# Linear attention and a ternary feed-forward on one core: the query stage pipelined over tiles, with small matmuls set on parts of the array

## The chip, the core and the metric

The kernel runs on one core of one Trainium2 chip. The metric is the time of one execution on the device in microseconds (us), the median of several runs. The profile and the trace are of one profiled execution of its own.

## What is computed

The input x is 4 x 2048 tokens of 512 features. After a layer norm it goes two ways, and the two results are joined:

```python
xn = _layernorm(x)                                # 4 x 2048 x 512
q, k, v = split(xn @ w_qkv.T)                     # 16 heads of 32
f(y) = exp(y @ rf.T / 8 - norm(y))                # 64 features a head
kv   = einsum('bhnf,bhnd->bhfd', f(k), v)         # 64 x 32 a head, over all 2048 tokens
den  = einsum('bhnf,bhf->bhn', f(q), f(k).sum(axis=2))
s = (f(q) @ kv / (den + 1e-6)) @ w_out.T + b_out
h = layernorm(gelu(xn @ ternary(W_fc).T)) * ln_w + ln_b
x + s * silu(h @ ternary(W_proj).T)
```

## The kernel before

The program is written by hand for each engine, with counting semaphores; the order on an engine is the order of the code. Tokens are taken in tiles of 512, four of them a batch (TB = 4), in sub-tiles of 128 (SUB = 4). The 512 columns of q are four groups of 128 (KD = 4), each of four heads; two heads are a pair (PAIRS = 8). Activations are held as a high and a low float16 part, so a projection of 512 x 128 is twelve matmuls of 512 columns.

The work of a batch is three stages. The **key stage** runs `kv_tile` for four tiles: project k and v (`project_T`, `project_v`), sums of squares for the norms (`square_sums`), key features of each sub-tile (`k_features`; VectorE subtracts the norm, ScalarE takes the exponential), and `kv_sums`, which adds v^T f(k) over the tokens in float32. A column of ones beside v gives the sums of the keys. The **query stage** runs `q_tile` four times; the **feed-forward stage** runs `ffn_tile` four times. Between the batches the key stage of the next follows the last `ffn_tile`.

`row` on each engine writes the order of the query and feed-forward stages. On TensorE the query stage of a tile is: projections of q, the output projection of the tile before (`out_project`, four times twelve matmuls), `square_sums`, `norms_T` (transposes of the norms), then a loop over the eight pairs: `q_feature` (three matmuls) and `minus_norm` (one), and `attend`, one float32 matmul that gives numerators in the upper half of a bank and denominators in the lower half. One projection group of the next tile is placed before the last `attend`.

`attend` waits for the exponential on ScalarE (`exp_q`), and, since two banks are used in turn, for `numerators` (VectorE) and `denominators` (ScalarE) of two pairs before. For each two pairs VectorE makes `reciprocals` (32 x 32 block transposes and a reciprocal), GpSimd multiplies and rounds (`attention_high`), and VectorE forms the low part (`attention_low`), whose result `attT` the output projection reads. Norms come from VectorE (`sums_out`, `roots`, `norm_rows`, `norms_out`); `split_low` and `square_low` of VectorE, `split_high` of ScalarE and `square_high` of GpSimd take a projection apart. `out_rows` (VectorE) stores the output projection. SyncE starts the loads and stores of the feed-forward stage after the last `attend` of a batch.

Of the kernel before, what the change touches and what calls it, by code (L numbers as in the profile page):

```python
# [53 lines left out]
VC = 65  # L54
# [13 lines left out]
def setup_constants():  # L68

    ident = np.eye(P, dtype=np.float32)  # L70
    sel = np.zeros((P, PAIRS * P), np.float32)
    for part in range(2):
        for h in range(HEADS):
            sel[part * HEADS + h, h * NF:(h + 1) * NF] = 1.0
    heads = np.zeros((P, 2 * KD), np.float32)
    for p in range(P):
        heads[p, p // DH] = 1.0
        heads[p, KD + p // DH] = 1.0 / SQ_LIFT
    pick = np.zeros((6, 2 * P), np.float32)
    pick[0:3, 0:P] = 1.0  # L80
    pick[3:6, P:] = 1.0
    return {"c_ident": ident, "c_sel": sel, "c_heads": heads, "c_pick": pick}


def build_program(nc, x, w_qkv, w_out, b_out, rf, w_fc, ln_w, ln_b, w_proj, c_ident, c_sel, c_heads, c_pick, out):
# [4 lines left out]
    with ExitStack() as ctx:  # L90
# [31 lines left out]
        def at(off, n, dt=F32):  # L122
# [7 lines left out]
        vv = at(R + 8192, SUB * PAIRS * VC).rearrange("p (s h c) -> p s h c", s=SUB, c=VC)  # L130
        qp = at(R, 2 * TOK).rearrange("p (a n) -> p a n", a=2)
        dn = at(R + 4096, 2 * TOK).rearrange("p (a n) -> p a n", a=2)
        dT = at(R + 8192, TOK)
        at32 = at(R + 10240, 2 * TOK).rearrange("p (a n) -> p a n", a=2)
        rT = at(R + 14336, SUB * 4)
        gh = at(R + 8192, 2 * TOK, F16).rearrange("p (a n) -> p a n", a=2)
        gl = at(R + 10240, 2 * TOK, F16).rearrange("p (a n) -> p a n", a=2)
# [13 lines left out]
        attT = xat[:, :, :].bitcast(F16).rearrange("p (a b) n -> p a (b n)", a=2).rearrange(  # L151
            "p a (g n) -> p a g n", g=KD)
# [53 lines left out]
        kvbank = ps[0:2]  # L206
        attbank = ps[0:2]
# [3 lines left out]
        tbank = ps[7]  # L211
        down = [ps[0], ps[1], ps[3], ps[4]]
# [25 lines left out]
        pe_att, a_dn, v_num = sem("pe_att"), sem("a_dn"), sem("v_num")  # L238
        v_dt, v_rt, v_rr, g_mul, g_ah, v_al = (sem("v_dt"), sem("v_rt"), sem("v_rr"), sem("g_mul"), sem("g_ah"),
                                               sem("v_al"))  # L240
# [8 lines left out]
        xr_in, o_out = sem("xr_in"), sem("o_out")  # L249
        sp_own, a_own, g_own, v_own = sem("sp_own"), sem("a_own"), sem("g_own"), sem("v_own")  # L250
# [11 lines left out]
        PU, FU = 64, 66  # L262

# [4 lines left out]
        def _(sp):  # L268
# [40 lines left out]
            def row(b, last):  # L309
                sp.wait_ge(pe_att, 32 * b + 32 + 2)  # L310
# [32 lines left out]
        def _(pe):  # L343
# [83 lines left out]
            def kv_sums(n, u, s):  # L427
# [10 lines left out]
            def out_project(u, n, s):  # L438
                pe.wait_ge(v_al, 4 * n + 4)
                pe.wait_ge(p_free, u + s + 1)  # L440
                for i, (wa, xa) in enumerate(((0, 0), (1, 0), (0, 1))):
                    for g in range(KD):
                        ins = mm(proj[s % 2][:, :], attT[:, xa, g, s * P:(s + 1) * P], wo[:, wa, g, :],
# [11 lines left out]
            def q_feature(f, p):  # L455
                pe.wait_ge(f_free, f + p + 1)
                o = feat[p % 2][:, :]
                c0 = (p % 2) * P
                mm(o, rfb[:, 0, c0:c0 + P], qkT[:, 0, p // 2, :], True, False)
                mm(o, rfb[:, 0, c0:c0 + P], qkT[:, 1, p // 2, :], False, False)  # L460
                mm(o, rfb[:, 1, c0:c0 + P], qkT[:, 0, p // 2, :], False, False)

            def minus_norm(p):
                mm(feat[p % 2][:, :], nsel[:, p, :], nrmT[:, :], False, True).then_inc(f_full, 1)

            def attend(n, f, p):
                pe.wait_ge(f_free, f + p + 1 + 2)
                pe.wait_ge(v_num, 8 * n + p + 1)
                pe.wait_ge(a_dn, 8 * n + p + 1)
                mm(attbank[p % 2][:, :], kvb[:, p, :], qp[:, p % 2, :], True, True).then_inc(pe_att, 1)  # L470

            def q_tile(b, t, n, u, f, off, noff, first):

                if first:

                    for j in range(2):
                        project_T(u, off, 0, (j,))
                        pe.wait_ge(v_kva, 8 * b + 8)
                        pe.wait_ge(f_free, f - 2 + j + 1)
                        for p in range(4):  # L480
                            c0 = (4 * j + p) * P
                            ins = nc.tensor.transpose(feat[j][:, p * 66:p * 66 + VC], kvs[0:VC, c0:c0 + P],
                                                      ident32[0:VC, 0:VC])
                        ins.then_inc(f_full, 1)
                    project_T(u, off, 0, (2, 3))
                    project_T(u + 4, noff, 0, (0,))
                else:
                    project_T(u, off, 0, (1, 2, 3))
                    for s in (0, 1):
                        out_project(u + 4, n - 1, s)  # L490
                square_sums(32 * b + 4 * t + 16, 8 * b + t + 4)
                if first:
                    pe.wait_ge(f_free, f + 2)
                    q_feature(f, 0)
                    q_feature(f, 1)
                    norms_T(n, b)
                    pe.wait_ge(v_nt, n + 1 + 1)
                    minus_norm(0)
                    minus_norm(1)
                else:  # L500
                    for s in (2, 3):
                        out_project(u + 4, n - 1, s)
                    norms_T(n, b)
                    q_feature(f, 0)
                    pe.wait_ge(v_nt, n + 1 + 1)
                    minus_norm(0)
                    q_feature(f, 1)
                    minus_norm(1)
                for p in range(PAIRS):
                    if p == PAIRS - 1 and not first:  # L510

                        if noff is not None:
                            project_T(u + 8, noff, 0, (0,))
                        else:
                            pe.wait_ge(f_free, f + PAIRS - 1 + 2)
                            up(snap(pe, 16 * b * TB), snap(pe, ((b * TB) % SLOTS) * XS), 0, 0)
                    attend(n, f, p)
                    if p + 2 < PAIRS:
                        q_feature(f, p + 2)
                        minus_norm(p + 2)  # L520
# [81 lines left out]
            def row(b, last):  # L602

                n0 = snap(pe, b * TB)
                q_tile(b, 0, n0, snap(pe, b * PU + 32), snap(pe, b * FU + 34), snap(pe, (n0 % SLOTS) * XS),
                       snap(pe, ((n0 + 1) % SLOTS) * XS), True)
                with pe.Fori(1, TB - 1) as t:
                    n = snap(pe, b * TB + t)
# [332 lines left out]
        def _(dve):  # L941
# [252 lines left out]
            def q_tile(b, t, n, u, f, first, last):  # L1194
# [3 lines left out]
                if first:  # L1198
                    clear_blocks(b)
# [287 lines left out]
```

## Time and profile before

| what | value |
|---|---|
| median of 3 runs | 2269.01 us (2267.38 to 2270.5) |
| the profiled execution | 2272.84 us, its span 2271.0 us |
| TensorE busy | 2108.2 us, 93% of the span |
| VectorE busy | 1622.4 us, 71% |
| ScalarE busy | 1006.4 us, 44% |
| GpSimd busy | 581.4 us, 26% |
| mean granted clock of TensorE | 0.977 |

The span runs from the first to the last instruction; the 1.84 us by which the execution is longer lie around it. A matmul's recorded duration goes to a modelled end, so consecutive matmuls overlap in the records; how fast they follow one another is read from the distance of their starts. In rows of the timeline consecutive instructions of one kind are merged into one row with their count. An engine's idle time stands in brackets with what ended it.

### The profile page before, as it was taken

The page shows a single profiled execution, that of the slowest core. Times are in us where ns is not written, and L with a number is a line of the kernel's source. Part 1 is how long each engine was busy: PE and PEld are TensorE (multiplying, and loading weights), DVE is VectorE, ACT ScalarE, POOL GpSimd, SP SyncE. Part 2 cuts the span into 40 slices and gives each one's busy share as a digit, 9 for nine tenths or more (in the row PEclk, how much of TensorE's full clock was granted, in tenths as well). Part 3 has the DMA queues.
Part 4 walks back from the last instruction along what each step waited for, and adds up shares of the span by engine and source line. Part 5 has one row for each costly group of instructions (what it writes and reads, how often), then busy time and mean ns, then how long its engine had stood idle before and what let it go on. Part 6 is the DMA issues. An engine that isn't in the chain of part 4 may idle for free. (4 is left out here: it accounts for less than half of the span.)

```text
span 2271.0 us, 38840 instructions
## 1 busy us (share of the span) xinstructions
PE 2108.2 (93%) x11672; PEld 1055.9 (46%) x11672; DVE 1622.4 (71%) x2898; ACT 1006.4 (44%) x1680; POOL 581.4 (26%) x562
## 2 busy tenths in 40 slices
PE   3898899999999899999989989999998998999995
PEld 2564344444456534344446634344445663444442
DVE  6777675688776576578886656658887666766888
ACT  3352343555533243455543333445553333345553
POOL 3322231022252232112243322302224322310223
PEclk9999999999999999999999989999999999999998
DMA  4130000011111000001101000000111000000111
GB/s 164 57 112 1 1 0 10 0 56 37 38 48 37 2 1 0 10 14 58 39 31 53 18 2 0 10 0 24 55 39 60 19 19 1 0 10 1 37 38 65
DMA packets 33391, 66.31 MB, mean 29 GB/s; under 512 B 3190, under 2 KB 3324, under 8 KB 32764
## 3 DMA queue, kind: packets, MB, share of 16 engines
q1 hardware_dynamic: 33276, 64.89, 8.4%
q8 instruction: 59, 0.97, 0.2%
q14 instruction: 56, 0.46, 0.1%
HBM read 48.10 MB, written 16.78 MB: 29 GB/s over the span
## 5 line engine op out<-in xcount | busy, mean ns | idle before, releaser
L649 ACT ACTIVATE arena<-bank 128x512 f32<-128x512 f32 (+2 forms) x640 | 369.4, 595 | 430.3 <-PE bank L345 399.3
L345 PE MATMUL bank<-xT,wfc 128*128 (+1 forms) x2048 | 488.2, 382 | 11.8 <-ACT arena L649 11.8
L345 PE MATMUL bank<-wpj,arena 128*128 (+1 forms) x2048 | 488.7, 381 | 9.5 <-DVE arena L1236 7.5
L345 PE MATMUL bank<-xT,wqkv 128*128 (+1 forms) x1536 | 353.3, 388 | 14.0 <-issue 9.8
L345 PEld LDWEIGHTS bank<-xT,wfc 128*128 (+1 forms) x2048 | 200.3, 98 | 258.2 <-ACT arena L649 14.3
L345 PEld LDWEIGHTS bank<-wpj,arena 128*128 128x128 f16 x2048 | 196.5, 98 | 263.8 <-ACT xat L649 20.4
L649 ACT ACTIVATE arena<-arena,wn 128x512 f16<-128x512 f32 x256 | 184.8, 722 | 289.2 <-PE bank L345 285.8
L1236 DVE SCALAR_TENSOR_TENSOR arena<-arena,wn 128x512 f16<-128x512 f32 x256 | 209.2, 817 | 138.6 <-ACT arena L649 131.9
L345 PEld LDWEIGHTS bank<-xT,wqkv 128*128 128x128 f16 x1536 | 151.0, 100 | 210.0 <-issue 44.1
L1245 DVE TENSOR_TENSOR arena<-arena 128x512 f32<-128x512 f32 x240 | 212.3, 884 | 0.0
L869 POOL TENSOR_TENSOR xat<-xat,S (+1 forms) x63 | 96.6, 1534 | 424.0 <-DVE xat L1290 424.0
L846 POOL TENSOR_TENSOR arena<-arena 128x512 f32<-128x512 f32 x64 | 85.6, 1338 | 392.4 <-DVE arena L1188 392.4
L345 PE MATMUL bank<-wqkv,xT 128*128 128x512 f16 x768 | 173.5, 383 | 4.0 <-DVE arena L1118 4.0
L1248 DVE TENSOR_TENSOR arena<-arena 128x512 f32<-128x512 f32 x240 | 176.9, 737 | 0.0
L649 ACT ACTIVATE arena<-bank,sc 128x512 f32<-128x512 f32 x128 | 87.5, 687 | 200.2 <-PE bank L345 200.0
L345 PE MATMUL bank<-wo,xat 128*128 128x512 f16 x768 | 170.4, 379 | 1.1 <-DVE arena L1077 0.4
L649 ACT ACTIVATE arena<-arena,sc 128x512 f32<-128x512 f32 x128 | 85.4, 714 | 189.1 <-DVE arena L1124 189.0
L1077 DVE SCALAR_TENSOR_TENSOR arena<-bank,arena 128x512 f16<-128x512 f32 x128 | 88.4, 691 | 108.5 <-ACT arena L649 107.7
L345 PE MATMUL bank<-arena,kvb 128*128 128x512 f32 x256 | 140.8, 632 | 22.8 <-DVE arena L1178 14.9
L649 ACT ACTIVATE arena<-arena 128x512 f32<-128x512 f32 x256 | 156.9, 613 | 0.0
L838 POOL TENSOR_SCALAR arena<-arena 128x512 f16<-128x512 f32 x128 | 89.5, 699 | 177.4 <-ACT arena L649 162.9
L1178 DVE COPY arena<-bank 64x512 f32<-64x512 f32 x128 | 85.7, 669 | 60.7 <-PE bank L345 59.2
(149 smaller groups left out, 2425.8 us busy)
## 6 DMA issues: line engine op xcount, KB each, us to landing
S<-in_L_attn_x SPq DMA_DIRECT2D x17, 1024.0 KB, 5.3
kvb<-in_L_attn_x SPq DMA_DIRECT2D x64, 256.0 KB, 2.7
out<-xat SPq DMA_DIRECT2D x64, 256.0 KB, 2.0
S<-in_L_attn_w_qkv SPq DMA_DIRECT2D x3, 1024.0 KB, 7.8
S<-in_L_ffn_W_fc SPq DMA_DIRECT2D x3, 1024.0 KB, 4.7
S<-in_L_ffn_W_proj SPq DMA_DIRECT2D x3, 1024.0 KB, 8.4
xat<-in_L_attn_w_out SPq DMA_DIRECT2D x1, 1024.0 KB, 12.1
xat<-in_L_ffn_W_fc SPq DMA_DIRECT2D x1, 1024.0 KB, 4.8
```

Of the source, the lines that this page charges most:

```text
L345: return nc.tensor.matmul(o, lhsT, rhs, start=start, stop=stop, skip_group_check=True, **kw)
L649: return nc.scalar.activation(o, i, f, **kw)
L838: g.tensor_scalar(sqh[:, gg, :], sqL[:, gg % 2, :], 1.0 / SQ_LIFT, 0.0, ALU.mult, ALU.add).then_inc(g_sqh, 1)
L846: g.tensor_tensor(a, a, dn[:, gg % 2, :], ALU.mult).then_inc(g_mul, 1)
L869: g.tensor_tensor(y, y, S[:, ds((e % 16) * D, D)], ALU.mult).then_inc(g_us, 1)
L1077: v.scalar_tensor_tensor(qkT[:, 1, g, :], proj[g % 2][:, :], QK_DOWN, qkT[:, 0, g, :], ALU.mult, ALU.subtract).then_inc(p_free, 1)
L1178: v.tensor_copy(at32[h:h + 64, (p // 2) % 2, :], attbank[p % 2][0:64, :]).then_inc(v_num, 1)
L1236: v.scalar_tensor_tensor(gl[:, i, :], gbuf[:, i, :], wn[:, ds(j, 1)], gh[:, i, :], ALU.mult, ALU.subtract).then_inc(v_gl, 1)
L1245: v.tensor_tensor(accg, accg, gbuf[:, i, :], ALU.add).then_inc(v_accg, 1)
L1248: v.tensor_tensor(accs, accs, gsq[:, i, :], ALU.add).then_inc(v_accs, 1)
```

## The change

- **Features in 64-row tiles.** `q_features` and `minus_norms` replace `q_feature` and `minus_norm`. The two pairs of a group take the rows 0 to 63 and 64 to 127 of the array, each contracting over its own 64 partitions, into two banks. The selector `nsel` and the norms are laid out twice for that.
- **Attention sums in 64-column tiles.** `attend` now handles the four heads of a group: two matmuls of 64 output columns for denominators, two for numerators, the two of each kind in the two column halves of the array. The numerators of a group then stand in 128 partitions of one bank. VectorE multiplies them with the reciprocals straight from the bank (`numerators`); ScalarE rounds (`attention_high`). GpSimd has no part in it any more, and `denominators` is called four times a tile instead of eight.
- **Order.** The four tiles are written out. `q_start` does the first tile's projection and norms. In `q_tile` a projection group of the next tile stands ahead of each group's features and sums. The output projection of a tile follows in the next tile's end (in the last tile it takes the place of the projections). `attT` exists twice, in turns.
- **Key sums per head.** `kv_sums` does sixteen matmuls of 33 x 64 instead of eight of 65 x 128, even heads in column tile 0 and odd heads in column tile 64 of one bank.
- The four first steps of the feed-forward stage (`up`) stand together behind the query stage; `gh` and `gl` lie elsewhere in the arena; TensorE raises a semaphore of its own (`settle`) ahead of tiled matmuls.

```diff
-                for p in range(PAIRS):
-                    ins = mm(kvbank[p // 4][0:VC, (p % 4) * P:(p % 4 + 1) * P], vv[:, s, p, :],
-                             kp[:, s % 2, p * P:(p + 1) * P], s == 0 and p % 4 == 0, s == SUB - 1)
+                for h in range(HEADS):
+                    r = 64 * (h % 2)
+                    ins = mm(kvbank[r:r + VC, (h // 2) * NF:(h // 2 + 1) * NF], vv[:, s, h, :],
+                             kp[:, s % 2, h * NF:(h + 1) * NF], s == 0 and h < 2, s == SUB - 1)
...
+            def q_features(f, d):
+                pe.wait_ge(f_free, f + 2 * d + 2)
+                settle(pe, pe_own)
+                for k, (wa, xa) in enumerate(((0, 0), (0, 1), (1, 0))):
+                    for h in range(2):
+                        r = slice(64 * h, 64 * h + 64)
+                        mm(feat[h][:, :], rfb[r, wa, h * P:(h + 1) * P], qkT[r, xa, d, :], k == 0, False)
+
+            def minus_norms(d):
+                for h in range(2):
+                    r = slice(64 * h, 64 * h + 64)
+                    mm(feat[h][:, :], nsel[r, 2 * d + h, :], nrmT[r, :], False, True).then_inc(f_full, 1)
+
+            def attend(q4, f, d):
+                pe.wait_ge(f_free, f + 2 * d + 4)
+                pe.wait_ge(a_dn, q4 + 1)
+                pe.wait_ge(v_num, q4 + 1)
+                settle(pe, pe_own)
+                for part, bank, done in ((1, denbank, pe_den), (0, numbank, pe_att)):
+                    for h in range(2):
+                        ins = mm(bank[d % 2][64 * h:64 * h + 64, :], kvb[:, 2 * d + h, 64 * part:64 * part + 64],
+                                 qp[:, 2 * (d % 2) + h, :], True, True)
+                    ins.then_inc(done, 1)
...
+            def q_tile(b, t, noff):
...
+                def fill(d):
+                    if t < TB - 1:
+                        project_T(snap(pe, b * PU + PI[t + 1]), noff, 0, (d,))
+                    else:
+                        out_project(b, TB - 2, d)
+
+                q_features(f, 0)
+                pe.wait_ge(v_nt, n + 1 + 1)
+                settle(pe, pe_own)
+                minus_norms(0)
+                for d in range(KD):
+                    if d < KD - 1:
+                        fill(d)
+                        q_features(f, d + 1)
+                        minus_norms(d + 1)
+                        attend(q4 + d, f, d)
+                    else:
+                        fill(d)
+                        attend(q4 + d, f, d)
+                if t < TB - 1:
+                    if t:
+                        out_project(b, t - 1, 0)
+                    pe.wait_ge(a_dn, q4 + 4 + 2)
+                    square_sums(32 * b + 4 * t + 20, 8 * b + t + 5)
+                    if t:
+                        out_project(b, t - 1, 1)
+                        out_project(b, t - 1, 2)
+                    norms_T(n + 1, b)
+                    if t:
+                        out_project(b, t - 1, 3)
...
+            def denominators(q4, d):
+                act.wait_ge(pe_den, q4 + 1)
+                act.wait_ge(v_num, q4 + 1)
+                A(dn[:, d % 2, :], denbank[d % 2][:, :], ACT.Copy, bias=DEN_EPS).then_inc(a_dn, 1)
...
+            def numerators(q4, d):
+                dve.wait_ge(pe_att, q4 + 1 + 2)
+                dve.wait_ge(v_rr, q4 + 1)
+                v.tensor_tensor(at32[:, d % 2, :], numbank[d % 2][:, :], dn[:, d % 2, :], ALU.mult).then_inc(v_num, 1)
```

The order on TensorE in the middle of a query tile. In both lists `wqkv` and `wo` are the projections' weights, `rfb` the random features, `nsel` the norm selector, `kvb` the attention's sums. Before, ahead of and in the loop over pairs:

```order
L345 MATMUL bank<-heads,arena 128x4 x32
...
L345 MATMUL bank<-wo,xat 128x512 x12
...
L452 MATMUL bank<-ident,nrm 128x128 x4
...
L345 MATMUL bank<-arena,kvb 128x512
L345 MATMUL bank<-arena,rfb 128x512 x3
L345 MATMUL bank<-nrmT,nsel 128x512
```

After the change, in tile 1:

```order
L347 MATMUL bank<-xT,wqkv 128x512 x12
...
L347 MATMUL bank<-arena,rfb 128x512 x6
L347 MATMUL bank<-nrmT,nsel 128x512 x2
L347 MATMUL bank<-arena,kvb 64x512 x4
...
L347 MATMUL bank<-wo,S 128x512 x12
...
L347 MATMUL bank<-heads,arena 128x4 x32
```

A whole projection group now stands between one group's sums and the next group's features, and the output projection has moved behind the last sums.

The order on VectorE at the end of a tile (`ssb` to `rsb` are the norms, `S` the stored output projection, the copy to `nrmT` releases the norm matmuls). Before, the norms come ahead of the loop over pairs:

```order
L1088 TENSOR_SCALAR ssb<-bank 128x64
L1098 TENSOR_SCALAR rt_t<-ssb 128x64
...
L1145 TENSOR_SCALAR nrm<-rsb 128x4x16
L1147 SCALAR_TENSOR_TENSOR nrm<-rsb,nrm 128x4x16
...
L1172 SCALAR_TENSOR_TENSOR S<-bank,sc,bo_h 128x512
...
L1152 COPY nrmT<-bank 128x512
```

After the change:

```order
L1171 RECIPROCAL arena<-arena 128x16
L1173 STREAM_TRANSPOSE arena<-arena 128x512
...
L1162 SCALAR_TENSOR_TENSOR S<-bank,sc,bo_h 128x512
...
L1075 TENSOR_SCALAR ssb<-bank 128x64
...
L1137 SCALAR_TENSOR_TENSOR nrm<-rsb,nrm 128x4x16 x2
...
L1178 TENSOR_TENSOR arena<-bank,arena 128x512
...
L1143 COPY nrmT<-bank 128x512
```

The next tile's norms now stand behind the reciprocals of the last group, and the last group's numerators between them and the copy.

## Rows read from the trace of the kernel before

**Rows 1.** The page: busy time of the engines, and the granted clock in 40 slices
```profile
PE 2108.2 (93%) x11672; PEld 1055.9 (46%) x11672; DVE 1622.4 (71%) x2898; ACT 1006.4 (44%) x1680; POOL 581.4 (26%) x562
...
PEclk9999999999999999999999989999999999999998
```

**Rows 2.** Stretches of TensorE: from:to, length, busy (count), granted clock, DMA share, GB/s
```profile
763.19:937.34 174.15, 160.59 (x761) 0.96 0.01 4
...
783.00:790.00 7.00, 5.85 (x14) 0.53 0.00 0
...
841.82:879.39 37.57, 36.67 (x182) 1.00 0.00 0
...
689.69:725.33 35.64, 35.64 (x275) 1.00 0.09 29
```

**Rows 3.** Timeline of TensorE, loop over pairs: start, length, instruction, count, idle before
```profile
867.08 1.02 PE L345 MATMUL bank<-arena,kvb 128*128 128x512 f32 x2
867.94 0.81 PE L345 MATMUL bank<-arena,rfb 128*128 128x512 f16 x3
...
868.80 1.02 PE L345 MATMUL bank<-arena,kvb 128*128 128x512 f32 x2
...
872.63 1.12 PE L345 MATMUL bank<-arena,kvb 128*128 128x512 f32 x2 [0.22 <-DVE arena L1178]
```

**Rows 4.** Timeline of TensorE, start of the query stage of the second batch
```profile
763.19 2.76 PE L345 MATMUL bank<-xT,wqkv 128*128 x12 [2.08 <-issue]
...
768.87 7.93 PE L345 MATMUL bank<-xT,wqkv 128*128 x36
777.41 0.95 PE L345 MATMUL bank<-heads,arena 128*128 128x4 f16 x32 [0.61 <-DVE arena L1083]
778.23 1.46 PE L345 MATMUL bank<-arena,rfb 128*128 128x512 f16 x6
782.74 0.58 PE L452 MATMUL bank<-ident,nrm 128*128 128x128 f16 x4 [3.06 <-DVE nrm L1147]
783.85 1.03 PE L345 MATMUL bank<-nrmT,nsel 128*128 128x512 f16 x2 [0.52 <-DVE nrmT L1152]
```

**Rows 5.** Timeline of TensorE, end of the same query stage
```profile
916.63 1.89 PE L345 MATMUL bank<-xT,wfc 128*128 x8
921.83 5.31 PE L345 MATMUL bank<-xT,wfc 128*128 x16 [3.31 <-ACT arena L649]
926.98 10.52 PE L345 MATMUL bank<-wo,xat 128*128 128x512 f16 x48
937.34 3.77 PE L345 MATMUL bank<-wpj,arena 128*128 128x512 bf16 x16
```

**Rows 6.** Timeline of TensorE, key stage: key features and key sums
```profile
638.15 1.60 PE L345 MATMUL bank<-rfb,arena 128*128 128x256 f16 x12 [3.67 <-DVE arena L1124]
...
714.82 1.91 PE L345 MATMUL bank<-arena 128*65 128x128 f32 x16
716.57 1.47 PE L345 MATMUL bank<-rfb,arena 128*128 128x256 f16 x12
```

**Rows 7.** Groups by line of that query stage: busy, mean ns | idle before
```profile
L345 PE MATMUL bank<-wo,xat 128*128 128x512 f16 x192 | 42.6, 379 | 0.2
...
L649 ACT ACTIVATE arena<-bank,sc 128x512 f32<-128x512 f32 x32 | 21.9, 687 | 50.1 <-PE bank L345 50.1
...
L1083 DVE SCALAR_TENSOR_TENSOR arena<-arena 128x512 f16<-128x512 f16 x16 | 12.0, 769 | 0.0
...
L1184 DVE STREAM_TRANSPOSE arena<-arena 128x512 f32<-128x512 f32 x16 | 11.3, 709 | 0.4
...
L1077 DVE SCALAR_TENSOR_TENSOR arena<-bank,arena 128x512 f16<-128x512 f32 x16 | 11.0, 690 | 7.6 <-ACT arena L649 7.5
L1192 DVE TENSOR_TENSOR xat<-arena,xat 128x512 f16<-128x512 f32 x16 | 10.9, 682 | 17.2 <-POOL xat L849 17.2
...
L1186 DVE RECIPROCAL arena<-arena 128x16 f32<-128x16 f32 x16 | 4.1, 254 | 0.6
```

More of the change, by code:

```diff
@@ L53 @@
 LN_EPS = 1e-5
-VC = 65
+VC = DH + 1
 GAMMA_EPS = 1e-6
@@ L73, in setup_constants @@
         for h in range(HEADS):
-            sel[part * HEADS + h, h * NF:(h + 1) * NF] = 1.0
+            for half in range(2):
+                sel[64 * half + part * HEADS + h, h * NF:(h + 1) * NF] = 1.0
     heads = np.zeros((P, 2 * KD), np.float32)
@@ L466, in attend @@
[L466 to L520, printed above, removed]
@@ L1201, in q_tile, with q_start @@
+            def q_start(b):
+                u, f, h4 = snap(dve, b * PU + PI[0]), snap(dve, b * FU + 34), snap(dve, 32 * b + 16)
+                r = snap(dve, 8 * b + 4)
+                clear_blocks(b)
+                for g in range(KD):
                     split_low(u, h4, g)
-                    if first and g < 2:
+                    if g < 2:
                         kv_blocks(b, f, g)
@@ L1219, in q_tile @@
-                norms_out(n)
-                if not first:
-                    out_rows(u + 4, toff, 3)
-                un = snap(dve, u + (4 if first else 8))
-                for p in range(PAIRS):
-                    numerators(n, p)
-                    if p == PAIRS - 1 and not last:
-                        split_low(un, h4 + 4, 0)
-                    if p % 2:
-                        reciprocals(n, p // 2)
-                    if p % 2 == 0 and 0 < p < PAIRS - 2:
-                        attention_low(n, p // 2 - 1)
@@ L1231, in q_tile, with fill @@
-                attention_low(n, 2)
+                norm_rows(4 * b, r)
+                norms_out(4 * b)
+            def q_tile(b, t):
+                q4, h4, r = snap(dve, 16 * b + 4 * t), snap(dve, 32 * b + 20 + 4 * t), snap(dve, 8 * b + 5 + t)
+                n = snap(dve, 4 * b + t)
+                last = t == TB - 1
+                def fill(d):
+                    if last:
+                        out_rows(b, t - 1, d)
+                    else:
+                        split_low(snap(dve, b * PU + PI[t + 1]), h4, d)
+                        square_low(h4, d)
+                fill(0)
+                for d in range(KD - 1):
+                    reciprocals(q4 + d, d)
+                    numerators(q4 + d, d)
+                    fill(d + 1)
+                    attention_low(q4 + d, t, d)
+                reciprocals(q4 + 3, 3)
+                if last:
+                    numerators(q4 + 3, 3)
+                    return
+                if t:
+                    out_rows(b, t - 1, 0)
+                sums_out(r)
+                roots(r)
+                norm_rows(n + 1, r)
+                if t:
+                    out_rows(b, t - 1, 1)
+                numerators(q4 + 3, 3)
+                norms_out(n + 1)
+                attention_low(q4 + 3, t, 3)
+                if t:
+                    out_rows(b, t - 1, 2)
+                    out_rows(b, t - 1, 3)
```

276 lines of the change are left out of this document (121 added, 155 removed).

## The prediction

> **What bounds the kernel now.** The page comes first: TensorE is busy 93% of the span, VectorE 71%, the rest under half, and the granted clock is full in nearly every slice [rows 1]. So time is won by giving TensorE less to do or fewer waits. The stretches place the two stages that the change touches: the query stage of a batch takes 174.15 us, a middle tile of it 37.57 us at full clock with little idle time, and a steady tile of the key stage 35.64 us with none at all [rows 2]. In the timeline the reader is to look at the starts: 48 matmuls of 512 columns take 937.34 - 926.98 = 10.36 us, 0.216 us each, so a projection group of twelve costs 2.59 us [rows 5]. A float32 matmul of 512 columns is two recorded halves and takes 867.94 - 867.08 = 0.86 us, 0.43 us a half; three feature matmuls and one of the norm take 868.80 - 867.94 = 0.86 us [rows 3]. Sums of squares take 0.82 us [rows 4], the key sums of a sub-tile 716.57 - 714.82 = 1.75 us for sixteen halves [rows 6].
>
> A middle query tile is thus 10.36 (projections) + 10.36 (output projection) + 0.82 + 0.22 (four transposes) + 6.9 (features of eight pairs) + 6.9 (sums of eight pairs) = 35.5 us of matmuls, and 2.1 us of waits. At the stage's start TensorE waits for norms (3.06 and 0.52 us) [rows 4], after which the clock is 0.53 for 7 us [rows 2]; at its end it waits 3.31 us for ScalarE [rows 5].
>
> **Features.** A group of two pairs has eight matmuls of 0.216 us, 1.73 us, as before. In two row halves with separate banks the two pairs may run side by side: 0.86 us. Bounds 0.86 and 1.73; no row of before shows two matmuls at once. I take 0.86, since the matmuls alternate between the halves and share neither rows nor bank. That takes 0.86 x 16 = 13.8 us off a batch.
>
> **Attention sums.** A group had two float32 matmuls, 1.72 us. It now has four, each as long, because a matmul's time goes by its streamed columns, not by its outputs (a half of the key sums, 65 outputs and 128 columns, takes 0.109 us [rows 6], a quarter of 0.43): 1.72 us if the two column halves run fully side by side, 3.44 us in turn. Between them lies the order. If starts keep program order and a second half waits for the first half of its own columns, only the second half of one matmul lies beside the first half of the next: five half-slots for four matmuls, 5 x 0.43 = 2.15 us. I take that. So this part gains nothing: it loses 0.43 us a group, and pays only by giving 128-partition results to the other engines.
>
> The Trainium skill, "TensorE: Matmul & The Clock Gate", Part 3, says that matmuls on different tiles overlap but start and end strictly in program order, and reports 2.38 times for three column tiles; by it the 2.15 us would hold. No row here shows it.
>
> **Change of the array's division.** The order goes from whole array to 64-row tiles, to 64-column tiles and back in each group: 13 changes a tile, 52 a batch, and six in each key tile. The rows of before have none. Lowest cost 0. Highest: the new division waits until the last matmul has left, 0.379 recorded - 0.216 spacing = 0.16 us [rows 3, 5, 7], and weights are then loaded with nothing to cover them, 1.12 - 1.02 = 0.10 us as after a wait [rows 3]: 0.26 us. I take 0.15 us, a little over the middle, 7.8 us a batch: the tail seems hard to avoid, the load not.
>
> **The rest of the query stage.** VectorE has for a group two block transposes and a reciprocal (2 x 0.71 + 0.25), the numerators (as the low part, 0.68), `split_low` 0.69, `square_low` 0.77 and `attention_low` 0.68 [rows 7]: 4.5 us beside TensorE's 2.59 + 0.86 + 2.15 = 5.6 us, so it stays hidden. ScalarE has two exponentials of 0.69 [rows 7] and four such operations, about 4 us; the exponentials have a group's sums and a projection as cover, over 4 us. GpSimd's multiplication goes to VectorE, in a fused step.
>
> What is late next is the norms, which now wait for the last reciprocals. In the middle tiles the output projection of the tile before covers them (10.36 us against 3.3 + 4.5). Tile 0 has none: counted from its last sums, the low part and reciprocals end at 3.3 us, the norm chain takes 4.1 (before, 4.5 lie between 778.23 and 782.74 with the latencies [rows 4]), transposes, numerators and copy 1.25: 8.65 us until the next tile's norm matmul, a new gap of some 7 us idle.
>
> A batch then is: start to the first norm matmul 20.9 us (783.85 - 763.19, and one VectorE operation more; the next tile's projection that left was no bound, as the squares were waited for [rows 4]); tile 0 with 0.2 + 10.36 + 3 x 0.86 + 4 x 2.15 = 21.8; low clock after the gap 2.5, as in the 7 us at 0.53 [rows 2]; tile 0's end 8.65, low clock again 2.0; tiles 1 and 2 with 10.36 + 10.36 + 0.82 + 0.22 + 3.45 + 8.6 + 0.1 = 33.9 each; tile 3 21.8; end 17.5 (four `up` 6.9, a wait of 0.2, 10.36), where the 3.31 us wait is gone as ScalarE no longer stands behind the last reciprocals. Sum 163.0, with the divisions 170.8: 174.15 - 170.8 = 3.35 us a batch, 13.4 us in four.
>
> **Key sums.** Thirty-two halves of 64 columns, each half as long as before: 0.9 us staggered (17 x 0.053), 1.75 us in turn; loads of weights are twice as many. Thirty-two pairs of load and matmul went through in 0.82 us in the sums of squares [rows 4], so 0.9 is near that limit; I take 1.1 us. Four sub-tiles gain 2.6 us, less 0.3 for the last exponential, then uncovered, less 6 x 0.15: 1.4 us a tile. Of sixteen tiles eleven run without such waits; the others stand behind VectorE (3.67 us in one [rows 6]) and get nothing. 11 x 1.4 = 15.4 us.
>
> **The sum.** 13.4 + 15.4 = 28.8 us off the profiled 2272.84 us gives 2244.0. That execution lies 3.83 us over the median of 2269.01, so the forecast is **2240 us**.
>
> **Rivals.** *Cheap changes, full overlap* (chance 0.17): sums 1.72 us, a change free, key sums 0.9 us. A batch 156.1 us, 4 x 18.05 = 72.2, and 11 x 3.1 = 34.1: **2163 us**. For it: matmuls of one division follow without a gap [rows 3]; against it: nothing shows that a new division may overlap the old.
>
> *Each change drains* (0.12): 0.26 us. A batch 163.0 + 13.5 = 176.5, 9.4 us lost in four; key tiles 2.6 - 0.3 - 1.56 = 0.74, 8.1 won: **2270 us**, no change. For it: 0.16 us of a matmul lie behind its columns [rows 5, 7]. The Trainium skill, "TensorEngine Tiling", Tiling Modes, Key Properties, says that changing the tiling mode drains TensorE; by that rule this rival would hold, and whether a drain costs all of 0.26 us no row here shows.
>
> *Float32 column tiles run in turn* (0.22), the other side: four matmuls of 0.86 us are 3.44 us a group, 20.6 us a batch more: 191.4 us, 4 x 17.25 = 69 lost, and key tiles lose 0.9 x 11 = 9.9: **2348 us**, slower. It decides from some 2.6 us a group on, where the forecast's 28.8 us (0.45 x 64 groups) are used up. For it: a float32 matmul is already split in halves that run one behind the other [rows 3]. Against it: the column halves have different weights and outputs.
>
> *No overlap at all* (0.06): row halves in turn too, 13.8 us a batch more: **2403 us**. The change would then not do what it is laid out for.
>
> **How the numbers follow.** The forecast has 0.43; its own range is 2204 (changes at 0.05 us, key sums 0.9) to 2281 us (0.25, 1.4). A change of 0.2%, 4.5 us, is about what a measurement of this kernel tells from none. Faster: 0.40 of the forecast, 0.17 and 0.02 of the draining case, 0.59; within it 0.02 and 0.05, 0.07; slower 0.01, 0.05, 0.22 and 0.06, 0.34. The range of 8 in 10 reaches from 2165 to 2350 us: it takes in the column tiles in turn, and leaves out the lowest part of the full overlap and the case without any.
>
> **What would show it.** Starts of `arena,kvb` to the next group's first matmul: 2.15 us, not 3.44; `arena,rfb` with `nsel` 0.86 us a group; between a projection's last start and the next division 0.15 us over the spacing; `kv_sums` near 1.1 us; in each batch a gap of some 7 us behind tile 0, and none of 3.31 us before the third `up`. Wrong would be a VectorE that TensorE waits for inside the groups, or a batch's query stage over 174 us.

## The result and the profile after

The changed kernel takes **2210.14 us** in the median (2209.42 to 2211.69, four runs) against 2268.22 us before (2267.38 to 2270.5, four runs): ratio 0.9743, 95% interval 0.9727 to 0.9758, so 58 us faster. The forecast was 2240 us, 28.8 us faster; the range of 2165 to 2350 us holds the result, and the gain is twice the one forecast. The profiled execution takes 2209.42 us, 63.4 us less than the one before; the stages below are those of the two profiled executions and add up to that.

The page of the changed kernel, busy time of the engines and the granted clock in 40 slices (before: [rows 1]):

```profile
PE 2029.7 (92%) x12984; PEld 964.0 (44%) x12984; DVE 1585.2 (72%) x2834; ACT 985.1 (45%) x1680; POOL 442.0 (20%) x434
...
PEclk9999899999999899999999989999999998999998
```

TensorE has 1312 matmul instructions more and 78.5 us less busy time. GpSimd falls from 26% to 20%; VectorE stays at the same share. Where the time went is read from the starts of the stages on TensorE (first projection of the query stage, first and last `down_step`):

| stretch, us | before | after | won |
|---|---|---|---|
| query stage, batch 1 | 175.59 | 162.62 | 12.97 |
| query stage, batch 2 | 174.15 | 162.71 | 11.44 |
| query stage, batch 3 | 175.83 | 162.67 | 13.16 |
| query stage, batch 4 | 169.80 | 159.89 | 9.91 |
| last `down_step` to the query stage, batches 2, 3, 4 | 158.86, 157.65, 156.59 | 153.76, 153.82, 150.03 | 15.5 together |
| first key stage, four feed-forward stages | | | 0.5 together |

The query stages give 47.5 us, forecast 13.4; the key stages 15.5, forecast 15.4. So the miss lies in the query stage alone. Stretches of the changed kernel: from:to, length, busy time of each engine (count), granted clock, DMA share, GB/s. They are the query stage of the second batch, seven microseconds behind its first norms, a middle tile, and a steady key tile (before: [rows 2]):

```profile
744.76:907.47 162.71, 149.17 (x832) 58.19 (x833) 100.66 (x206) 59.02 (x104) 9.88 (x16) 0.94 0.02 4
768.21:775.21 7.00, 7.00 (x30) 2.27 (x28) 0.81 (x2) 3.31 (x6) 0.62 (x1) 0.73 0.00 0
835.10:868.72 33.62, 33.62 (x198) 13.17 (x196) 23.80 (x50) 13.21 (x24) 2.47 (x4) 1.00 0.00 1
707.71:740.96 33.25, 33.05 (x336) 20.40 (x336) 23.21 (x51) 12.50 (x20) 11.15 (x13) 1.00 0.00 0
```

The middle tile, 37.57 us before, has no idle time left and the full clock: 33.62 us is what TensorE needs. The timeline of one group in it, TensorE (before: [rows 3]):

```profile
838.11 0.82 PE L347 MATMUL bank<-arena,rfb 64*128 64x512 f16 x6
838.76 0.38 PE L347 MATMUL bank<-nrmT,nsel 64*128 64x512 f16 x2
839.07 1.94 PE L347 MATMUL bank<-arena,kvb 128*64 128x512 f32 x8
840.94 2.76 PE L347 MATMUL bank<-xT,wqkv 128*128 x12
843.64 0.82 PE L347 MATMUL bank<-arena,rfb 64*128 64x512 f16 x6
```

Starts are to be subtracted. Six feature matmuls take 0.65 us, three times the 0.216 us of one: two run at a time. Two norm matmuls take 839.07 - 838.76 = 0.31, one slot of 0.216 and 0.09 to 0.10 for the change to column halves. The projection takes 2.70 instead of 2.59, again 0.11 over. The sums take 1.87: four half-slots of 0.43 are 1.72, a change 0.10, and 0.05 remain (the first slot is a little longer). So the sums themselves are **1.77 us**, not 2.15. Looked at one by one, the eight halves start in pairs, at 839.07 (and 0.01 later), 839.55, 839.98 and 840.41.

Start of the stage, end of tile 0, and the key sums (before: [rows 4, 6]):

```profile
740.00 1.09 PE L347 MATMUL bank<-arena 128*33 128x64 f32 x32 [0.20 <-ACT arena L653]
744.76 4.41 PE L347 MATMUL bank<-xT,wqkv 128*128 x12 [3.67 <-issue]
...
761.11 0.96 PE L347 MATMUL bank<-heads,arena 128*128 128x4 f16 x32 [3.20 <-DVE arena L1070]
766.44 0.59 PE L455 MATMUL bank<-ident,nrm 128*128 128x128 f16 x4 [4.37 <-DVE nrm L1137]
...
792.52 0.95 PE L347 MATMUL bank<-heads,arena 128*128 128x4 f16 x32 [0.92 <-DVE arena L1070]
798.52 0.61 PE L455 MATMUL bank<-ident,nrm 128*128 128x128 f16 x4 [5.05 <-DVE nrm L1137]
```

The new gap behind tile 0 is there: 0.92 and 5.05 us idle, and the norm matmul of the next tile starts 800.31 - 791.53 = 8.78 us after the end of the last sums, which start at 789.66 and take 1.87 (forecast 8.65). The rows of the stage's end have no wait of 3.31 us (before: [rows 5]):

```profile
890.20 7.08 PE L347 MATMUL bank<-xT,wfc 128*128 x32
897.11 10.52 PE L347 MATMUL bank<-wo,xat 128*128 128x512 f16 x48
907.47 3.77 PE L347 MATMUL bank<-wpj,arena 128*128 128x512 bf16 x16
```

What was not foreseen is the second row of the start, 744.76: the stage now starts after 3.67 us of "issue" (2.08 before), and its first twelve matmuls take 4.3 us instead of 2.6, mostly at the lower of the two clocks, 1.2 GHz of 2.4. The third batch of the kernel before already started so (4.28 us for twelve, after 2.42 us of "issue").

### The profile page after: what moved, and what is told of

It is laid out like the page before. It is cut to its first block and busy times, and to the rows that moved or that the text cites. A ratio compares the mean times of both kernels' runs of the same rounds, so it can differ in the third digit from the quotient of the medians.

```text
span 2207.6 us, 40530 instructions
## 1 busy us (share of the span) xinstructions
PE 2029.7 (92%) x12984; PEld 964.0 (44%) x12984; DVE 1585.2 (72%) x2834; ACT 985.1 (45%) x1680; POOL 442.0 (20%) x434
## 5 line engine op out<-in xcount | busy, mean ns | idle before, releaser
L653 ACT ACTIVATE arena<-bank 128x512 f32<-128x512 f32 (+1 forms) x576 | 330.0, 596 | 393.7 <-PE bank L347 371.7
L347 PE MATMUL bank<-xT,wfc 128*128 (+1 forms) x2048 | 481.8, 379 | 0.0
L347 PE MATMUL bank<-xT,wqkv 128*128 (+1 forms) x1536 | 363.5, 393 | 18.7 <-issue 12.7
L849 POOL TENSOR_SCALAR arena<-arena 128x512 f16<-128x512 f32 x128 | 79.6, 622 | 521.9 <-ACT arena L653 495.5
L347 PE MATMUL bank<-rfb,arena 128*128 128x256 f16 x768 | 103.0, 288 | 29.2 <-DVE arena L1111 29.2
L866 POOL TENSOR_TENSOR frs<-fv,mhalf 128x4 f32<-128x4 f32 x16 | 16.2, 1015 | 543.4 <-DVE fv L1277 543.4
L347 PE MATMUL bank<-arena,kvb 128*64 128x512 f32 x512 | 124.0, 605 | 0.0
L653 ACT ACTIVATE arena<-bank,sc 128x512 f32<-128x512 f32 x128 | 81.1, 689 | 82.5 <-PE bank L347 82.5
L347 PEld LDWEIGHTS bank<-wqkv,xT 128*128 (+1 forms) x768 | 74.4, 98 | 92.7 <-DVE arena L1105 4.0
```

The costliest lines, as they stand in the source:

```text
L347: return nc.tensor.matmul(o, lhsT, rhs, start=start, stop=stop, skip_group_check=True, **kw)
L653: return nc.scalar.activation(o, i, f, **kw)
L849: g.tensor_scalar(sqh[:, gg, :], sqL[:, gg % 2, :], 1.0 / SQ_LIFT, 0.0, ALU.mult, ALU.add).then_inc(g_sqh, 1)
L866: g.tensor_tensor(frs[:, :], fv[:, :], mhalf[:, :], ALU.pow).then_inc(g_rs, 1)
```

## The experiments

Times are medians of four runs; each kernel also ran beside the kernel before on the same chip, with a ratio and a 95% interval. The changed kernel is 2210.1 us (0.9743). The kernel before took 2268.2 to 2270.9 us beside them, so a difference between two kernels holds to some 2 or 3 us.

**Order within the sums.** `attend` takes both matmuls of one column half, then both of the other:

```diff
-for part, bank, done in ((1, denbank, pe_den), (0, numbank, pe_att)):
-    for h in range(2):
+for h in range(2):
+    for part, bank, done in ((1, denbank, pe_den), (0, numbank, pe_att)):
```

> The order of the four matmuls of attend is changed: denominators and numerators of the first column half, then of the second, instead of alternating between the halves. Theory (the two column halves work side by side, and TensorE starts matmuls in program order): only the last half matmul of the first column half then lies beside the first of the second, seven half-slots of 0.43 us = 3.0 us a group instead of 1.77, 64 groups x 1.25 = 80 us more, about 2290 us. Rival 1 (each column half has its own queue and takes its matmuls independently of the program order): still 1.77 us, no change, 2210 us. Rival 2 (nothing overlaps; a float32 matmul on a 64-column tile simply takes half as long): no change, 2210 us.

Measured: 2211.4 us, ratio 0.974 (0.9724 to 0.9757), no change. The theory as written falls: starts do not keep the program's order. Timeline of this kernel, one group on TensorE; then the row of the same matmuls at 842.62, which leaves out the first, ended by then:

```profile
841.97 1.94 PE L347 MATMUL bank<-arena,kvb 128*64 128x512 f32 x8
843.85 2.76 PE L347 MATMUL bank<-xT,wqkv 128*128 x12
```

```profile
841.99 1.07 PE L347 MATMUL bank<-arena,kvb 128*64 128x512 f32 x3
```

Still 1.88 us from sums to projection. The first half starts at 841.97, its neighbour at 841.99, although in the program four halves of the first column half now stand ahead of any of the second. Both rivals would give this result; the run with a repeat below tells them apart.

**Order within the features**, three matmuls of one row half, then three of the other:

```diff
-for k, (wa, xa) in enumerate(((0, 0), (0, 1), (1, 0))):
-    for h in range(2):
+for h in range(2):
+    for k, (wa, xa) in enumerate(((0, 0), (0, 1), (1, 0))):
```

> The six feature matmuls of a group run three on the upper row half, then three on the lower, instead of alternating. Theory (row halves side by side, starts in program order): the first of the lower half starts beside the last of the upper, and the first norm matmul beside the last of the lower: six slots of 0.216 us with the norms instead of four, 0.43 us a group, 64 x 0.43 = 28 us more, about 2238 us. Rival (a matmul on a 64-row tile takes half as long by itself, or the halves have queues of their own): no change, 2210 us.

Measured: 2211.3 us, ratio 0.9744 (0.9727 to 0.976): no change here either. One by one, the six still start in pairs (839.08 and 839.09, 839.31 and 839.32, 839.52 and 839.53).

**One column half given twice the work:**

```diff
-for h in range(2):
+for h in (0, 1, 0):
     ins = mm(bank[d % 2][64 * h:64 * h + 64, :], ...
```

> In attend the matmul of the first column half is issued twice for denominators and twice for numerators (first half, second half, first half again; the repeat writes the same values), so a group has four float32 matmuls on one column half and two on the other. Theory (each column half is a queue of its own, 0.86 us a matmul on it, both side by side): 4 x 0.86 = 3.44 us a group instead of 1.72, 64 x 1.72 = 110 us more, about 2320 us. Rival (no overlap, a float32 matmul on a 64-column tile takes half as long, 0.43 us): 6 x 0.43 = 2.58 us, 64 x 0.86 = 55 us more, about 2265 us.

Measured: 2314.8 us, ratio 1.0198 (1.0181 to 1.0215), 104.7 us more. Timeline, one group:

```profile
876.88 3.65 PE L347 MATMUL bank<-arena,kvb 128*64 128x512 f32 x12
880.46 2.76 PE L347 MATMUL bank<-xT,wqkv 128*128 x12
```

3.58 us instead of 1.87: 1.71 more, twice 0.86. A matmul on a column half costs its full 0.86 us there; the two halves work side by side, and the fuller one sets the time. The rival of half the time falls. With the run before: each column half takes its own matmuls in turn, whatever stands between them in the program, at least over runs of two.

**Order within the key sums**, where runs can be longer. First all even heads, then all odd ones; second, four and four:

```diff
-for h in range(HEADS):
+for h in (*range(0, HEADS, 2), *range(1, HEADS, 2)):
```

> kv_sums takes the eight even heads first and then the eight odd ones, instead of alternating between the two column halves. Theory (side by side only where neighbours in the program differ in column half): 31 of 32 slots of 0.053 us instead of 16, 1.02 us becomes some 1.75 us, 0.75 us in each sub-tile; with eleven to thirteen of sixteen tiles bound by TensorE that is 33 to 39 us more, 2243 to 2249 us. Rival (the loads of weights set the 1.02 us, not the overlap): no change, 2210 us.

```diff
-for h in range(HEADS):
+for h in (0, 2, 4, 6, 1, 3, 5, 7, 8, 10, 12, 14, 9, 11, 13, 15):
```

> kv_sums takes four even heads, four odd, four even, four odd, instead of alternating. In one run of eight each the sums took 1.72 us, in alternation 1.02 us, while two or three matmuls in a run cost the attention sums and features nothing. Theory (each column half is a queue that holds a few instructions ahead, so a longer run blocks the other half until part of it has been issued): between, 1.2 to 1.5 us a sub-tile, 2214 to 2220 us. Rival 1 (queues deep enough for four matmuls of two halves): 1.02 us, 2210 us. Rival 2 (no overlap between runs of small matmuls at all): 1.65 us, 2225 us.

Measured: 2227.1 us (0.9802 to 0.9835) for runs of eight; 2216.4 us with a wide spread (2210.8 to 2220.5; 0.9739 to 0.9785) for runs of four. Timelines of a sub-tile, the changed kernel (a run of one), runs of four, runs of eight:

```profile
702.38 1.09 PE L347 MATMUL bank<-arena 128*33 128x64 f32 x32
703.40 1.48 PE L347 MATMUL bank<-rfb,arena 128*128 128x256 f16 x12
```

```profile
701.15 1.40 PE L347 MATMUL bank<-arena 128*33 128x64 f32 x32
702.48 1.48 PE L347 MATMUL bank<-rfb,arena 128*128 128x256 f16 x12
```

```profile
703.60 1.78 PE L347 MATMUL bank<-arena 128*33 128x64 f32 x32
705.31 1.48 PE L347 MATMUL bank<-rfb,arena 128*128 128x256 f16 x12
```

1.02, 1.33 and 1.71 us. So the overlap does depend on order once a run is long. How far the engine looks is seen in the single starts. In the run of eight, sixteen recorded halves, the first odd head starts at 704.30 us, beside the thirteenth half; in the run of four, eight halves, at 701.40, beside the fifth. Three waiting halves of a busy column half are passed over in either case, and the attention sums in turn needed no more than three (the features two).

The first expectation's price of a sub-tile (1.75) came close; its total of 33 to 39 us did not, 17 us were measured. From one tile's start to the next, the steady key tiles take 35.65 us instead of 33.45, so 2.2 more and not 4 x 0.69 = 2.76, as the last two sub-tiles stand together and overlap there; and only nine tiles, those behind the first of batches 2 to 4, lose that much. The query stages do not tell the orders apart: with runs of eight the second batch starts at full clock (161.09 us), the third at the lower one (163.26).

**Key sums as before the change**, the rest as changed:

```diff
-for h in range(HEADS):
-    r = 64 * (h % 2)
-    ins = mm(kvbank[r:r + VC, (h // 2) * NF:(h // 2 + 1) * NF], vv[:, s, h, :], ...
+for p in range(PAIRS):
+    ins = mm(kvbank[p // 4][0:VC, (p % 4) * P:(p % 4 + 1) * P], vv[:, s, p, :], ...
```

> The key sums alone are as before the change: eight matmuls of 65 x 128 a sub-tile into two banks, with the copy out, the transposes and the blocks that go with them; the query stage keeps its new form. Theory (the stages add up: 5.1 us in each of three batches lie in the key stage): about 15 us more, 2225 us. Rival (the shorter time between the feed-forward stage and the query stage comes from the new order or the longer issue gap hides part of it): less than 5 us, 2210 to 2215 us.

Measured: 2222.5 us, ratio 0.9791 (0.9774 to 0.9807), 12.4 us more. The stages show why it is less than 15.5: with the old key sums the stretch from the last `down_step` to the query stage of the second batch is 159.19 us instead of 153.76, but the query stage behind it 161.01 instead of 162.71. Its start in this kernel:

```profile
744.71 3.66 PE L347 MATMUL bank<-arena 128*65 128x128 f32 x32
750.60 2.76 PE L347 MATMUL bank<-xT,wqkv 128*128 x12 [2.23 <-issue]
```

With short key sums the issue gap is 1.44 us longer (3.67), and the clock behind it is the lower one. How much of that clock is the key sums' doing is not shown: the kernel before has the same key sums as this run, and one of its two gaps was followed by the lower clock too.

**Features on the whole array again:**

```diff
-r = slice(64 * h, 64 * h + 64)
-mm(feat[h][:, :], rfb[r, wa, h * P:(h + 1) * P], qkT[r, xa, d, :], k == 0, False)
+mm(feat[h][:, :], rfb[:, wa, h * P:(h + 1) * P], qkT[:, xa, d, :], k == 0, False)
```

> The features and norms of a group are again matmuls on the whole array (contracting over 128 partitions, the rows of the other pair being zero in the weights; the second copy of the selector is zero); order, sums and key sums stay as changed. Theory (row halves run side by side, 0.65 + 0.21 us a group, against 8 x 0.216 = 1.73 us; one change of division less, 0.10 us): 64 x (0.86 - 0.10) = 49 us more, about 2259 us. Rival (the features lie in the shadow of another wait, or the row halves win less): under 25 us, below 2235 us.

Measured: 2253.2 us, ratio 0.9917 (0.9898 to 0.9935), 43 us more; the four query stages are some 48 us longer (theory 49). The rest is a few us shorter, as the last two `down_step`s of three batches ran at full clock here (3.77 us instead of 5.31). In the timeline features, norms and the change of division take 871.48 - 869.66 = 1.82 us, against 0.96 in the changed kernel: the 0.86 us of the forecast.

```profile
869.66 1.46 PE L347 MATMUL bank<-arena,rfb 128*128 128x512 f16 x6
870.95 0.59 PE L347 MATMUL bank<-nrmT,nsel 128*128 128x512 f16 x2
871.48 1.94 PE L347 MATMUL bank<-arena,kvb 128*64 128x512 f32 x8
```

**More changes of division.** The projection is cut in three around the features and norms:

```diff
-fill(d)
+project_T(u, off, 0, (d,), parts=(0,))
 q_features(f, d + 1)
+project_T(u, off, 0, (d,), parts=(1,))
 minus_norms(d + 1)
+project_T(u, off, 0, (d,), parts=(2,))
 attend(q4 + d, f, d)
```

> In the first three groups of the first three tiles the projection's twelve matmuls are issued in three parts, ahead of the features, between features and norms, and between norms and sums: six changes of the array's division a group instead of three, 36 groups x 3 = 108 more in the run, the same matmuls. Theory (a change costs 0.10 us, as the starts of the changed kernel show): 11 us more, 2221 us. Rival 1 (the forecast's 0.15 us): 16 us, 2226 us. Rival 2 (a full drain, 0.26 us): 28 us, 2238 us. Rival 3 (free): 2210 us.

Measured: 2226.3 us, ratio 0.9807 (0.9791 to 0.9824), 16.1 us more. Timeline:

```profile
842.66 1.04 PE L347 MATMUL bank<-xT,wqkv 128*128 x4
843.63 0.39 PE L347 MATMUL bank<-nrmT,nsel 64*128 64x512 f16 x2
843.95 1.04 PE L347 MATMUL bank<-xT,wqkv 128*128 x4
844.92 1.94 PE L347 MATMUL bank<-arena,kvb 128*64 128x512 f32 x8
```

By starts, four projection matmuls take 0.97 us instead of 0.86 and a pair of norm matmuls 0.32 instead of 0.216: 0.10 to 0.11 us a change. By the total, TensorE's waits for ScalarE grow by 1.9 us (new waits of 0.47 us before the second features of a tile), so that 14.2 us are left for 108 changes, 0.13 us each. That is too much: a group without a wait takes 852.64 - 846.79 = 5.85 us instead of 5.53, 0.107 us a change, but the features of the third group of a tile start 0.17 us late (853.78 instead of 853.61), too little to be counted as a wait, twelve times in the run. So a change costs 0.10 to 0.11 us; free changes, the forecast's 0.15 and a drain of 0.26 us are out. The semaphore that TensorE raises (`settle`) is not the price: the changes back to a projection have none and cost the same.

**Sums directly behind their own features**, without cover:

```diff
-fill(d)
-q_features(f, d + 1)
-minus_norms(d + 1)
 attend(q4 + d, f, d)
+fill(d)
+q_features(f, d + 1)
+minus_norms(d + 1)
```

> The attention sums of a group stand directly behind its own features and norms; projection and next features come after. Theory (matmuls alone make the time where the exponentials are covered; uncovered, two exponentials and the latency, 1.7 us from the norm's start, less its 0.31 us, are waited for in every group): 64 x 1.4 = 90 us more, about 2300 us. Rival (the cover is worth little, as VectorE and ScalarE set the pace anyway): under 20 us, 2210 to 2230 us.

Measured: 2318.0 us, ratio 1.0213 (1.0196 to 1.023), 108 us more. The waits of TensorE in this kernel (us in total, times, longest) hold most of it; in the changed kernel the same line reads 7.9 us in 14.:

```profile
PE bank L347 <- ACT arena L653: 87.7, 63, 2.1
```

The mean granted clock also falls, from 0.966 to 0.955; an estimate from these two means and the spans is some 60 us more at half clock, which costs up to 30 us. So the new matmuls pay only with the new order: the exponentials need the projection as cover.

**A projection in each idle stretch.** The next tile's first projection group moves into the two waits for norms of a batch, and tiles 0 and 1 run one group ahead:

```diff
 square_sums(32 * b + 16, 8 * b + 4)
+project_T(snap(pe, b * PU + PI[1]), noff, 0, (0,))
 norms_T(4 * b, b)
...
     if t:
         out_project(b, t - 1, 2)
+    else:
+        project_T(snap(pe, b * PU + PI[2]), nnoff, 0, (0,))
     norms_T(n + 1, b)
```

> The next tile's first projection group is moved into the two idle stretches of each batch in which TensorE waits for norms (4.37 us in the stage's start, 5.05 us at the end of tile 0); the projections of tiles 0 and 1 then run one group ahead. Theory (idle time is filled with 2.59 us of work, the last sums of these tiles stay covered by the sums ahead of them): 8 x 2.59 = 21 us less, 2189 us, and up to 10 us less again where the low clock behind the gaps goes. Rival (the moved matmuls run at the low clock, 5.2 us a group, and push the norms back): 4 us less at most, 2206 us or slower.

Measured: **2174.5 us** (2173.1 to 2176.4), ratio 0.9579 (0.9563 to 0.9595): the best of all, 35.6 us below the changed kernel; the theory had 21, and up to 31 with the clock. The four query stages give 32 us of it. Timeline at the two places:

```profile
752.68 4.36 PE L347 MATMUL bank<-xT,wqkv 128*128 x12
757.20 0.38 PE L455 MATMUL bank<-ident,nrm 128*128 128x128 f16 x4 [0.16 <-issue]
...
779.86 4.43 PE L347 MATMUL bank<-xT,wqkv 128*128 x12
785.02 0.40 PE L455 MATMUL bank<-ident,nrm 128*128 128x128 f16 x4 [0.73 <-DVE nrm L1144]
```

The moved matmuls do run at the lower clock, as the rival said (4.4 us for twelve), but that time was idle; and the next projection behind them is at full clock. The query stage of the second batch is 154.50 us.

**Splits ahead of the sums' chain, and norms ahead of the last reciprocals**, both on top of it, against the 2.14 us that TensorE now waits for squares:

```diff
+if t < 2:
+    high(d)
 denominators(q4 + d - 1, d - 1)
-high(d)
+if t >= 2:
+    high(d)
```

> On top of the early projections (2174.5 us): in the first two tiles ScalarE takes a projection apart ahead of the group's denominators, and VectorE ahead of the reciprocals. Theory (the 2.14 us that TensorE waits for the squares at the end of tile 0 come from the splits standing behind the sums' chain): the wait goes, up to 4 x 2.1 = 9 us less, about 2166 us. Rival (VectorE's chain to the norms is the bound there, so that the wait moves to the norms behind): 2172 to 2175 us.

> On top of the early projections and early splits: at the end of tile 0 VectorE makes the norms ahead of the last reciprocals. Theory (the two block transposes and the reciprocal, 1.7 us, leave the chain to the norms, and the rest of the wait for them is covered by the projection): 4 to 8 us less than without it, 2159 to 2165 us. Rival (the wait for norms was covered already, or the last numerators become late for the next tile's first sums): no gain or a loss, 2166 us or more.

Measured: 2211.4 us (0.9714 to 0.9751) and 2214.0 us (0.9729 to 0.9765): the first loses all 36 us again, and the second wins nothing on top. Timeline of the first, ScalarE and TensorE:

```profile
778.32 0.63 ACT L660 ACTIVATE S<-arena 128x512 f16<-128x512 f32 x1 [3.53 <-DVE arena L1188]
...
785.10 0.63 ACT L660 ACTIVATE S<-arena 128x512 f16<-128x512 f32 x1 [3.53 <-DVE arena L1188]
...
787.12 1.94 PE L347 MATMUL bank<-arena,kvb 128*64 128x512 f32 x8 [2.24 <-ACT arena L660]
```

The splits had been ScalarE's work while VectorE made the reciprocals. With the denominators last, ScalarE stands 3.53 us in every group of these tiles for the numerators, its next exponentials wait behind, and a group takes 785.10 - 778.32 = 6.78 us on ScalarE, against 843.64 - 838.11 = 5.53 on TensorE in the changed kernel. About 1 us of the 3.53 comes from VectorE's own move: its reciprocals start at 782.53, 0.97 us after the denominators end, behind the splits. The two moves were not tried apart. Neither side of my expectation had this.

## Why the direction was right and the forecast half the gain

**The step that failed: the attention sums.** The forecast took 2.15 us a group from the assumption that starts keep the program's order, so that half-slots are staggered. Measured are 1.77 us, four half-slots with their starts in pairs. 64 groups x 0.38 = 24.3 us. The fault was to assume that a matmul starts only after the one ahead of it in the program: the engine passes over up to three waiting halves of a busy column half. That the halves run side by side is shown by the repeat (3.58 us, 1.71 more), and that program order is not what binds them by the two runs in turn (no change).

The Trainium skill, "TensorE: Matmul & The Clock Gate", Part 3, says that matmuls on different tiles overlap, starting and ending strictly in program order. The overlap agrees with the trace; the order of starts does not (841.97 and 841.99 us above), and the measurement decides. By that rule the sums would have been 2.15 us, as forecast.

The Trainium skill, "TensorEngine Tiling (Array Packing)", Tiling Modes, Key Properties, says that tiles work independently and can load weights and multiply in parallel: the paired starts agree, as long as no more than three halves have to be passed over. Its other rule there, that a change of tiling mode drains TensorE, agrees with a cost of 0.10 to 0.11 us a change; whether a drain is the cause no run here shows. In the trace the weights of the sums are loaded only with their first matmul, at 839.07, 0.09 us after the slot of the norms' matmuls ends, while the norms' own, inside a division, are loaded at 838.55 for a start at 838.76.

**The change of division** was put at 0.15 us, and measured 0.10 to 0.11: 208 x 0.04 to 0.05 = 8 to 10 us. Together with the sums that is 33 to 35 us, about the 34.1 us that the query stages won beyond the forecast. That it comes out so closely is luck in part: a later start and a cheaper low clock, below, work against each other.

**What held.** Features: 0.86 us a group, shown by undoing them. VectorE hidden inside the groups: no wait in the middle tile. Tile 0's end: 8.78 against 8.65. The end of the stage without the 3.31 us wait: 907.47 - 890.20 = 17.27 against 17.5. Cover for the exponentials: shown by removing it.

**What missed besides.** The stage's start to the first norm matmul takes 768.21 - 744.76 = 23.45 us, not 20.9, 1.7 of it the lower clock under the first twelve matmuls. The clock behind the gaps cost less than forecast: tile 0 takes 23.32 us against 21.48 for tile 3, which has as many matmuls at full clock, 1.8 us (forecast 2.5); tile 1 takes 34.79 against 33.62 for tile 2, 1.2 us (forecast 2.0). The key sums came out at 15.5 for 15.4 by accident: 1.02 us a sub-tile for 1.1, 33.45 us from one steady tile to the next against 35.64 (2.2 won, 1.4 forecast), but nine tiles and not eleven, 1.6 and 1.25 us given back in the issue gap of the second and third batch, and 1.5 to the lower clock in the last two `down_step`s ahead of the third. By undoing each, clock included, the features are worth 43 us and the key sums 12.4; the 3 us that are left of the 58 are a remainder, in which the removed waits, the new gap, the changes of division and the clock were not taken apart.

**The rivals.** "Cheap changes, full overlap" (2163 us) had the right overlap and the wrong price of a change. Draining changes of 0.26 us, column tiles in turn and no overlap at all are out. What stays open: what the 0.10 us of a change consist of, and why the jump that makes the issue gap (last section) takes as long as it does.

## What to carry to other kernels

Two halves of the array can be given work without care for strict alternation as long as a run on one half leaves no more than three recorded pieces waiting, where a float32 matmul is two (runs of three float16 matmuls or two float32 ones cost nothing here); price them by the fuller half, and charge some 0.1 us whenever the division changes. Look for work that is ready when TensorE waits for a short serial chain: one moved projection group in each such wait won 36 us here, more than half of what the whole change won. Before moving an engine's work earlier, ask what it was filling: the splits moved ahead of the denominators turned a hidden chain into the bound.

## What the hardware showed that was not expected

- Matmuls on different column or row halves start out of program order: runs of two (attention sums) and three (features) cost nothing, runs of four 0.31 us and of eight 0.69 us a sub-tile of key sums. Three waiting halves are passed over, no more. Whether an increment on the last matmul of the program then still says that the other half's are done was not tried.
- The last batch is not entered through the jump back of the outer loop, and has no issue gap at all: in the changed kernel 1.02 us from the last key sums to the stage, against 4.76, full clock at the start, and a query stage of 159.89 instead of 162.7 us. The difference is some 6.5 us a batch, clock included. The trace shows the jump: the branch at the end of the outer loop (L645, L641 before) takes 3.7 us in the two batches where it goes back, 3.5 and 3.8 us before the change, and 67 ns where it falls through. The gap is what matmuls already given to the engine leave uncovered of it: with the short key sums the branch begins 0.16 us ahead of the last of them (740.71 and 740.87), in the run with the old ones 1.51 us ahead (746.59 and 748.10). What the branch spends its time on no run shows. Rows of the last batch, and of the branch after and before (shortest, median and longest of three in ns, first and last start in us):

```profile
1804.97 1.09 PE L347 MATMUL bank<-arena 128*33 128x64 f32 x32 [0.19 <-ACT arena L653]
1805.99 2.76 PE L347 MATMUL bank<-xT,wqkv 128*128 128x512 f16 x12
```

```profile
L645 PEldq COMPARE_BRANCH  x3: 67/3713/3721, 740.7 to 1805.7; - x3
```

```profile
L641 PEldq COMPARE_BRANCH  x3: 67/3451/3788, 759.3 to 1858.0; - x3
```

- Gaps of 3.28 us (runs of eight, full clock behind it) and 3.29 us (early projections, 4.43 us for twelve matmuls behind it) were followed by different clocks, and so were 3.28 and 3.23 us within the run of eights, and 2.08 (full) and 2.42 us (lower) in the kernel before: the length of a gap alone does not tell which.
